# Four dense layers in split float32: one level of Strassen's algorithm in the first three

## What was changed

Blocks have 1,024 rows, as two tiles of 512, and there are four. In each of the first three layers the weights, the input features and the two row tiles form 2 x 2 blocks, and seven products M1 to M7 stand for the eight. A product runs over all its input chunks k, and within each over all its output chunks f (eight banks in layers 1 and 2, four in layer 3). Its weight operand can be a sum of two slabs of 1,024 columns (by VectorE in layer 2, by GpSimd in 1 and 3), its activation operand a sum of two tiles (by VectorE); the sum is split into high and low as before. Activations are kept unsplit, and tiles are split when they are used. Block 0 (five products, and layer 4's slabs) and block 1 (three products) store split slabs to a DRAM tensor, 1 MB each, and later blocks load them. The loops are written out. M4 is followed by M2 in the same banks, M5 by M3, M1 by M7; the rest is joined on VectorE.

```diff
-SQUARES = 8
-TILES_PER_QUAD = 4
-STAGES = 2
+SLAB = 1024
+RAWS = 4
+SLABS = 4
+TILES = 4
+SUMS = 2
+AHEAD = 3
+PRODUCTS = {
+    "M1": (((0, 0), (1, 1)), ALU.add, ((0, 0), (1, 1)), ALU.add),
+    "M2": (((1, 0), (1, 1)), ALU.add, ((0, 0),), None),
+    "M3": (((0, 0),), None, ((0, 1), (1, 1)), ALU.subtract),
+    "M4": (((1, 1),), None, ((1, 0), (0, 0)), ALU.subtract),
+    "M5": (((0, 0), (0, 1)), ALU.add, ((1, 1),), None),
+    "M6": (((1, 0), (0, 0)), ALU.subtract, ((0, 0), (0, 1)), ALU.add),
+    "M7": (((0, 1), (1, 1)), ALU.subtract, ((1, 0), (1, 1)), ALU.add),
+}
+CONTINUES = {"M2": "M4", "M3": "M5", "M7": "M1"}
+SAVED = (("M2", "M5", "M1", "M7", "R1"), ("M4", "M3", "M6"))
...
+    one_by_one = ("M4", "M2", "M5", "M3", "M1", "M7", "M6")
+    in_turn = ("M4", "M5", "M2", "M3", "M1", "M6", "M7")
...
         @block.sync
...
+            def load(g):
+                b, la, i, s = order_of_slabs[g]
+                m = la.order[i]
+                if from_kept[g]:
+                    at = first_save[(la.index, "R1" if la is L4 else m, s)][1]
+                    wait_slot(sp, g)
+                    sp.dma_start(w[:, g % SLABS, :, :].bitcast(F32).rearrange("p a n -> p (a n)"),
+                                 kept[at]).then_inc(kept_loaded[g % SLABS], 16)
+                    return
+                for q, at in zip(raw_no[g], raw_slabs(la, m, s)):
+                    if q >= RAWS:
+                        before, j = slab_of_raw[q - RAWS]
+                        if j == 1:
+                            by, count = join_no[before]
+                            sp.wait_ge(w_joined[by], count)
+                        else:
+                            sp.wait_ge(w_split, split_no[before])
+                    sp.dma_start(stage[:, q % RAWS, :], w_slabs[at]).then_inc(stage_loaded[q % RAWS], 16)
+            def save(g):
...
+                sp.wait_ge(w_split, split_no[g])
+                sp.dma_start(kept[at], w[:, g % SLABS, :, :].bitcast(F32).rearrange("p a n -> p (a n)"))\
+                    .then_inc(kept_stored[g % SLABS], 16)
...
+                if g > 0:
+                    load(g)
+                if g >= 2 and g - 2 in save_no:
+                    save(g - 2)
...
         @block.vector
...
+            def finish(b, la, m):
...
+                for f in range(la.ft):
+                    source = bank_of(b, la, m, f)[:]
+                    x1, x2 = target(la, 0, 0, f), target(la, 1, 1, f)
+                    wait_bank(dve, b, la, m, f)
+                    if m == "M2":
+                        nc.vector.tensor_scalar(x2, source, -1.0, None, ALU.mult).then_inc(m2_negated, 1)
+                    if m == "M5":
+                        dve.wait_ge(m4_copied, joins(b, la, f))
+                        nc.vector.tensor_tensor(x1, x1, source, ALU.subtract).then_inc(m5_taken, 1)
...
+            for n, (b, la, i, k) in enumerate(order_of_tiles):
+                m = la.order[i]
+                for t in sums_at(n):
+                    if t in sum_no:
+                        join_tile(t)
+                if k % la.steps == 0:
+                    g = slab_of(n) + AHEAD
+                    if g in join_no and join_no[g][0] == "dve":
+                        join_slab(dve, nc.vector, g)
+                    if g - 1 in split_no:
+                        split_slab(g - 1)
+                if n + 2 < len(order_of_tiles):
+                    split_tile(n + 2)
+                beside(b, la, m, k)
+                if k == la.kt - 1:
+                    finish(b, la, m)
...
         @block.tensor
...
+                for f in range(la.ft):
...
+                    nc.tensor.matmul(to, wh, hi, start=k == 0 and not on, stop=False, skip_group_check=on)
+                    nc.tensor.matmul(to, wh, lo, start=False, stop=False, skip_group_check=on)
+                    done = nc.tensor.matmul(to, wl, hi, start=False, stop=end, skip_group_check=on)
```

More of the change, by code:

```diff
@@ L33 @@
 N = 512
-SQUARES = 8
-TILES_PER_QUAD = 4
-STAGES = 2
[L37 to L40, removed]
-class Layer:
[L46 to L58, removed]
@@ new lines, with __init__ @@
+CONTINUES = {"M2": "M4", "M3": "M5", "M7": "M1"}
+HALVES = {"R1": 1, "R0": 0}
+SAVED = (("M2", "M5", "M1", "M7", "R1"), ("M4", "M3", "M6"))
+FEATURE_ORDER = ((0, 2, 1, 3), (2, 3, 0, 1))
+class Layer:
+    def __init__(self, index, kt, ft, order, before):
+        self.index, self.kt, self.ft, self.order = index, kt, ft, order
+        self.steps = SLAB // P // ft
+        self.slabs = kt // self.steps
+        n = len(order)
+        own = {"slab": n * self.slabs, "tile": n * kt, "pe": n * (kt - 1 + ft),
+               "join": ft if n == 7 else 0, "w": (4 if n == 7 else 1) * self.slabs, "col": (2 if n == 7 else 1) * ft}
+        self.first = {k: before.get(k, 0) for k in own}
+        self.after = {k: before.get(k, 0) + own[k] for k in own}
@@ new lines, in build, with slab_at, tile_at, slab_of @@
+def build(nc, x, w_slabs, columns, out_bias, out, widths):
+    blocks = x.shape[0]
+    k_in = widths[0] // P
+    tiles = [w // P for w in widths]
+    one_by_one = ("M4", "M2", "M5", "M3", "M1", "M7", "M6")
+    in_turn = ("M4", "M5", "M2", "M3", "M1", "M6", "M7")
+    layers, before = [], {}
+    for i, order in enumerate((one_by_one, one_by_one, in_turn)):
+        layers.append(Layer(i, tiles[i] // 2, tiles[i + 1] // 2, order, before))
+        before = layers[-1].after
+    layers.append(Layer(3, tiles[3], tiles[4], ("R1", "R0"), before))
+    total = layers[-1].after
+    L1, L2, L3, L4 = layers
+    assert [la.ft for la in layers] == [8, 8, 4, 4] and k_in == 4 and total["w"] == w_slabs.shape[0]
+    order_of_slabs = [(b, la, i, s) for b in range(blocks) for la in layers
+                      for i in range(len(la.order)) for s in range(la.slabs)]
+    order_of_tiles = [(b, la, i, k) for b in range(blocks) for la in layers
+                      for i in range(len(la.order)) for k in range(la.kt)]
+    def slab_at(b, la, i, s):
+        return b * total["slab"] + la.first["slab"] + i * la.slabs + s
+    def tile_at(b, la, i, k):
+        return b * total["tile"] + la.first["tile"] + i * la.kt + k
+    def slab_of(n):
+        b, la, i, k = order_of_tiles[n]
+        return slab_at(b, la, i, k // la.steps)
+    def bank_count(b, la, m, f):
+        return b * total["pe"] + la.first["pe"] + la.order.index(m) * (la.kt - 1 + la.ft) + la.kt + f
+    def used(n):
+        b, la, i, k = order_of_tiles[n]
+        if k == la.kt - 1:
+            return bank_count(b, la, la.order[i], la.ft - 1)
+        return b * total["pe"] + la.first["pe"] + i * (la.kt - 1 + la.ft) + k + 1
+    def joins(b, la, f):
+        return b * total["join"] + la.first["join"] + f + 1
+    def halves_done(b, m, f):
+        return (b * 2 + L4.order.index(m)) * L4.ft + f + 1
+    def raw_slabs(la, m, s):
+        if la is L4:
+            return [la.first["w"] + s]
+        return [la.first["w"] + (o * 2 + k) * la.slabs + s for o, k in PRODUCTS[m][0]]
+    def parts(la, m, k):
+        if la is L4:
+            return [(k // L3.ft, HALVES[m], k % L3.ft)]
+        return [(half, r, k) for half, r in PRODUCTS[m][2]]
+    first_save, saves_by = {}, [[0] * SLABS for _ in range(blocks + 1)]
+    from_kept, load_no, save_no, raw_no, split_no, join_no = {}, {}, {}, {}, {}, {}
+    loads, saves, raws, splits, pairs = [0] * SLABS, [0] * SLABS, 0, 0, {"dve": 0, "pool": 0}
+    for g, (b, la, i, s) in enumerate(order_of_slabs):
+        m = la.order[i]
+        key = (la.index, "R1" if la is L4 else m, s)
+        from_kept[g] = first_save.get(key, (blocks, 0))[0] < b
+        if from_kept[g]:
+            loads[g % SLABS] += 1
+            load_no[g] = loads[g % SLABS]
+            continue
+        raw_no[g] = [raws + j for j in range(len(raw_slabs(la, m, s)))]
+        raws += len(raw_no[g])
+        splits += 1
+        split_no[g] = splits
+        if len(raw_no[g]) == 2:
+            by = "dve" if la is L2 else "pool"
+            pairs[by] += 1
+            join_no[g] = (by, pairs[by])
+        if b < len(SAVED) and m in SAVED[b]:
+            first_save[key] = (b, len(first_save))
+            saves[g % SLABS] += 1
+            save_no[g] = saves[g % SLABS]
+            saves_by[b + 1][g % SLABS] = saves[g % SLABS]
+    slab_of_raw = {q: (g, j) for g, qs in raw_no.items() for j, q in enumerate(qs)}
+    sum_no, tile_of_sum = {}, []
+    for n, (b, la, i, k) in enumerate(order_of_tiles):
+        if len(parts(la, la.order[i], k)) == 2:
+            sum_no[n] = len(tile_of_sum)
+            tile_of_sum.append(n)
+    def sums_at(n):
+        late = [t for t in (n + 2, n + 3) if t < len(order_of_tiles)]
+        return [t for t in late if (t == n + 2) == (order_of_tiles[t][1] is L2 and order_of_tiles[t][2:] == (0, 0))]
+    kept = nc.dram_tensor("kept", (len(first_save), P, 2 * SLAB), F32, kind="Internal").ap()
@@ L106, in build @@
-        tiles, chunks = tile, chunk
-        assert tiles == w_tiles.shape[0] and layers[3].quads == 1
```

(218 more changed lines are left out.)

472 lines of the change are left out of this document (273 added, 199 removed).

## The computation

```python
# r_x: (4096, 512); layers 512 -> 2048 -> 2048 -> 1024 -> 512 -> 1, all float32
xw = x @ cross_w
h = x * xw[:, None] + cross_b + x
h = relu(h @ W1.T + b1)
h = relu(h @ W2.T + b2)
h = relu(h @ W3.T + b3)
h = relu(h @ W4.T + b4)
return h @ Wo.T + bo
```

## Baseline

| what | before |
|---|---|
| time, median of 3 runs (lowest to highest) | 2644.04 us (2643.02 to 2644.66) |
| profiled execution: span | 2643.0 us |
| profiled execution: instructions | 32,916 |
| DVE busy, share of the span | 950.9 us, 36% |
| ACT busy, share of the span | 901.6 us, 34% |
| POOL busy | 0.4 us |
| read from DRAM, written | 260.08 MB, 0.02 MB |
| mean rate of the DMA engines | 99 GB/s |

### Its profile

One profiled execution on the slowest core, in us unless ns is written; L12 is line 12 of the kernel. 1 busy time (PEld: TensorE's weight loads), 2 busy tenths in 40 slices (PEclk: granted clock), 3 DMA queues, 4 the chain that ended last, 5 costly groups with the idle time before them and its releaser, 6 DMA issues.

```text
span 2643.0 us, 32916 instructions
## 1 busy us (share of the span) xinstructions
PE 2622.9 (99%) x11552; PEld 2169.7 (82%) x11552; DVE 950.9 (36%) x1028; ACT 901.6 (34%) x1157; POOL 0.4 (0%) x5
## 2 busy tenths in 40 slices
PE   7999999999999999999999999999999999999999
PEld 6888888888888888888888888888888888888887
DVE  5323443234422344223452234522344223442222
ACT  5322353223422335322252333422234333352222
POOL 0000000000000000000000000000000000000000
PEclk9999999999999999999999999999999999999999
DMA  4232332232332223222233222322223222222221
GB/s 136 96 96 96 100 110 100 95 96 95 111 101 98 95 95 109 97 95 95 96 110 97 99 97 95 111 95 96 97 96 115 95 95 95 95 96 95 95 97 54
DMA packets 70888, 260.42 MB, mean 99 GB/s; under 512 B 8010, under 2 KB 8010, under 8 KB 69970
## 3 DMA queue, kind: packets, MB, share of 16 engines
q1 hardware_dynamic: 70866, 260.12, 29.7%
HBM read 260.08 MB, written 0.02 MB: 98 GB/s over the span
## 4 chain that ended last, share of the span: by engine, by line
PE 99%; DVE 0%; DMA 0%; SPq 0%; ACT 0%; issue 0%; DVEq 0%
PE bank L404 33%; PE bank L405 33%; PE bank L406 33%; DMA stage<-w_tiles 0%; PE bank L412 0%; PE bank L413 0%; DVE x_raw L328 0%; SPq L193 0%; DVE w_lo L247 0%; DVE feat_lo L334 0%; DVE relu L323 0%; ACT w_hi L205 0%; DVE acc L268 0%; DVE out_row L352 0%; DVE acc_lo L344 0%
## 5 line engine op out<-in xcount | busy, mean ns | idle before, releaser
L404 PE MATMUL bank<-odd_hi,w_hi 128*128 128x512 f32 x2304 | 896.3, 389 | 0.0
L405 PE MATMUL bank<-odd_lo,w_hi 128*128 128x512 f32 x2304 | 896.3, 389 | 0.0
L406 PE MATMUL bank<-odd_hi,w_lo 128*128 128x512 f32 x2304 | 896.3, 389 | 0.0
L247 DVE TENSOR_TENSOR w_lo<-stage,w_hi 128x1024 fp32r<-128x1024 f32 x480 | 588.0, 1225 | 522.4 <-ACT w_hi L205 488.9
L205 ACT ACTIVATE w_hi<-stage 128x1024 fp32r<-128x1024 f32 x480 | 509.6, 1062 | 602.0 <-PE bank L406 589.6
L218 ACT ACTIVATE relu<-bank,cols 128x512 f32<-128x512 f32 x352 | 242.8, 690 | 1128.7 <-PE bank L406 1128.7
L404 PEld LDWEIGHTS bank<-odd_hi,w_hi 128*128 128x128 f32 x2304 | 432.4, 188 | 90.0
L406 PEld LDWEIGHTS bank<-odd_hi,w_lo 128*128 128x128 f32 x2304 | 432.4, 188 | 89.8
L405 PEld LDWEIGHTS bank<-odd_lo,w_hi 128*128 128x128 f32 x2304 | 432.4, 188 | 89.6
L404 PE MATMUL bank<-even_hi,w_hi 128*128 128x512 f32 x1024 | 398.3, 389 | 0.0
L405 PE MATMUL bank<-even_lo,w_hi 128*128 128x512 f32 x1024 | 398.3, 389 | 0.0
(11 more groups left out here) (34 smaller groups left out, 452.3 us busy)
## 6 DMA issues: line engine op xcount, KB each, us to landing
stage<-w_tiles SPq DMA_DIRECT2D x480, 512.0 KB, 3.3
x_raw<-x SPq DMA_DIRECT2D x7, 1024.0 KB, 6.1
x_raw<-x SPq DMA_DIRECT2D x4, 256.0 KB, 4.2
out<-out_row SPq DMA_DIRECT2D x8, 2.0 KB
cols<-columns SPq DMA_DIRECT2D x1, 28.0 KB, 1.9
bias_out<-out_bias SPq DMA_DIRECT2D x1, 0.0 KB
```

The source lines that it names most:

```text
L247: nc.vector.tensor_tensor(w_lo[:, slot, :], stage[:, slot % STAGES, :], w_hi[:, slot, :].bitcast(F32), ALU.subtract).then_inc(w_split, 1)
L404: nc.tensor.matmul(target[:], wh, hi[:, k, :], start=k == 0, stop=False)
L405: nc.tensor.matmul(target[:], wh, lo[:, k, :], start=False, stop=False)
L406: last = nc.tensor.matmul(target[:], wl, hi[:, k, :], start=False, stop=k == layer.k - 1)
```

## Timing with the edit

Run time went down by 5.9%.

| | before | after |
|---|---|---|
| time, median | 2644.01 us (2643.02 to 2644.66, 4 runs) | 2488.12 us (2484.68 to 2490.99, 4 runs) |
| ratio | 1 | 0.9409 (95% interval 0.9395 to 0.9422) |
| profiled execution: span | 2643.0 us | 2489.2 us |

The account below looks back on a forecast made before the run. TensorE was taken to bound the kernel; 2339 us left after removing matmuls, plus 80, 20, 15, 15 and 18 us of added costs, gave 2487, rounded down to 2475 us, with a range of 2395 to 2565 us.

Parts of the forecast that it names:

- The unrounded sum of the forecast: Whole kernel: 2339 + 80 + 20 + 15 + 15 + 18 = 2487 us, before rounding down to 2475 us.
- The removed matmuls: First three layers, four blocks: 1,344 fewer matmuls at 0.227 us take 305 us off, leaving about 2339 us.
- all that the forecast let pass there: Last two blocks: 257 us of VectorE work per block fits in some 580; kept 1 MB slabs land in about 6 us.
- The two-part slabs of the second layer in the first block: Load, join and split take about 7.8 us per slab, 2.4 us too long; forty slabs, less slack, cost about 80 us.
- Other slabs: Two-part saved slabs of the first block's other layers cost another 20 us; the second block costs 15 us.
- VectorE's work in the short products of the first layer: VectorE's eight joins per short first-layer product cost about 15 us.
- Start and tail: A longer start and tail of the kernel add 18 us.
- The rounding down: Whole kernel: the sum of 2487 us is rounded down to 2475 us, since the waits partly overlap.
- The strongest way to a slower kernel: Each of 84 products holds TensorE up 4 us at its end: 2339 + 336 = 2675 us; chance of slower 0.04.

## Looking back

### Why the prediction was right

The forecast was 2475 us in a range of 2395 to 2565 us; 2488.12 us was measured, from 2644.01 us. The unrounded sum of the forecast, 2487 us, met it closer than its terms deserve, for two of them were wrong in opposite directions.

**The main cause.** TensorE sets the time, and it makes 10,208 matmuls in place of 11,552 at an unchanged 0.2266 us (578.4 us for 2,553 in the third block, 578.6 us for 2,555 in the kernel before). That takes 1,344 x 0.2266 = 305 us off. About 154 us come back in the first two blocks as waits of TensorE and as slower matmuls, 91 us of them in the second layer of the first block (395.8 us, where its 1,344 matmuls need 304.5 us). Of these 91 us 78 are due to one ring of dependences. A slab's two raw halves are loaded when the slab two before it has been split; VectorE joins them, and only behind that join takes the low part that frees the buffers for the next load. With only the order of join and low part exchanged, the kernel took 2395.98 us, and that layer 317.9 us.

**The removed matmuls: right.** The forecast said that taking matmuls away shortens the end directly, by 305 us. The last two blocks run at the pace of the kernel before (1199.6 us for 5,294 matmuls, with the fourth layer of the second block), so all that the forecast let pass there (tiles split on use, joins on VectorE, kept slabs of 1 MB loaded three slabs ahead) is indeed hidden.

**The two-part slabs of the second layer in the first block: right mechanism, two sizes off.** The forecast gave each 7.8 us: 3.3 and 1.6 us for the halves, two passes of 1.225 us, the rest semaphores, and took the same for slabs with and without a save. Without a save it is 7.27 us, less than the 7.35 us of the transfers and passes alone, so the semaphores were put too high. With a save it is 8.68 us: the 1 MB store of an earlier slab is issued right behind the pair of halves (at 186.92 and 187.77 us), and the pair is joined about 6.3 us after its issue in place of 4.9. The forecast worked out 6.3 us for all that a saved slab moves, but left it out of the chain. Of 91 us (80 were forecast) 36 are due to the saves: with none of them in the first block its second layer took 359.4 us.

That the transfers as such were not the limit is shown by the same exchange of order: in the stretch from 155 to 190 us the DMA engines went from 73% busy at 240 GB/s to 100% at 361 GB/s, and TensorE from 131 matmuls to 156. The Trainium skill, "DMA: Bandwidth & Descriptors", Specifications, gives about 358 GB/s as the DRAM's limit per core; the 361 GB/s of that stretch lie close to it, but as a limit the traces do not bear it out: from 500 to 510 us the changed kernel moves 420 GB/s.

**Other slabs: the sum right in the first block by luck, too low in the second.** Joins and saves in the first and third layer of the first block were put at 20 us, VectorE's work in the short products of the first layer at 15 us for all blocks. Measured: 13 + 22 = 35 us in the first block, and under 1 us in the first layer of the three others. That term was misplaced: the first layer's short products cost nothing once their slabs are kept. The second block lost 25 us where 15 were forecast.

**Start and tail: too high.** The forecast added 18 us for a longer start and tail. The first matmul of a layer came at 22.76 us in place of 16.02 us, and after the last one both kernels run on for some 6 us, so 7 us were to be added. Of the 154 us in the blocks some 10 are in the kernel before too: outside its layers' matmuls at full pace it spends 2643.0 - 11,520 x 0.2266 = 33 us, and start and tail are 22 of these. So the new waits are 144 us where 130 were forecast, and the two errors, 14 too low and 11 too high, nearly cancel. The rounding down, for waits that overlap, took 12 us off that were not saved.

**The strongest way to a slower kernel came in a few products only.** It had each of the 84 products (seven in each of three layers, in four blocks) hold TensorE up for 4 us at its end. Three products of the second layer of the first block did, for 10.6, 11.4 and 9.6 us, two of its first layer for 4.0 and 3.9 us, and one of the second block for 2.6 us: 42 us in all, inside the 154. In the last two blocks the windows show no such loss: TensorE goes at full pace from product to product.

**What the forecast did not see: TensorE's clock.** Over the second layer of the first block the mean granted clock is 0.92, and the records hold only two levels, full and half (2.4 and 1.2 GHz). In the waits of that layer it falls, and matmuls after a wait then take nearly twice as long: 12 in a stretch of 5 us, where a stretch at the full clock holds 23 (columns: the stretch, its length, busy time and count of TensorE, of its weight loads, VectorE, ScalarE and GpSimd, the clock, the DMA engines' share, GB/s).

```profile
205.00:210.00 5.00, 5.00 (x12) 3.93 (x13) 0.00 (x0) 0.00 (x0) 0.00 (x0) 0.50 0.85 229
235.00:240.00 5.00, 5.00 (x23) 4.13 (x22) 2.96 (x3) 1.58 (x2) 0.00 (x0) 1.00 0.69 254
```

The Trainium skill, "TensorE: Matmul & The Clock Gate", section "HAM oscillation — how this bites in real kernels", says that waits for transfers between bursts of matmuls bring the array back to half its clock; the trace agrees, with 0.92 here and 1.00 throughout the blocks without waits. TensorE's busy time gives an estimate of the clock's part: about 24 of the 91 us are longer matmuls, the rest standstill. How much of that lengthens the kernel was not separated: where a ring sets the pace of the slabs, a slower TensorE in part only fills time in which it would have waited. With the order exchanged the mean clock of that layer is 0.98.

**Rivals.** VectorE's load is not the cause: it is busy for 206.44 us of 395.8 us there, and for 211.89 us when the layer takes 317.9 us. Nor do ready tiles that stand behind the join in VectorE's order explain it, though 17 of TensorE's 20 waits in that layer (36.0 of 67.6 us) name a tile's low part: with the tile's low part put ahead of the join the kernel took 2484.1 us, and TensorE waited 31.8 us, in 17 waits, for the slab's low part in its place. A rival that was not tested by itself is the place of the passes that free the banks at a product's end, which stand behind the join too (the other 31.6 us). Two things speak against it: over the end of M2 the joins keep their pace (8.29 us from one to the next), and with join and low part exchanged, these passes still behind the join, the same three waits come to 9.0 us.

**Left open.** With the order exchanged some 53 us beyond TensorE's pace remain (14 and 16 us in the first and third layer of the first block, 13 us in its second). A longer staging area, which would open the ring in another way, was not tried, nor an order that frees the banks at a product's end ahead of the join.

### What to carry to other kernels

When work is staged through a few buffers, follow the ring: from the step that frees a buffer, to the load, to the step that uses it, back to the one that frees. Where one engine does both steps, let it free buffers before it waits for the next load; here that order alone was worth 92 us at no more work. When less is multiplied, ask first for the stage in which the operands are made anew: here its feed, and not the average load of an engine, set what was left of the gain.

### What was not expected of the hardware

A half of a slab takes longer to land in the faster kernel: in the median 6.6 us from issue to landing with the low part ahead of the join, 5.7 us as the change was made, 3.3 us before, at 221, 212 and 99 GB/s over the whole kernel. So the landing time of a transfer says little when another can be asked for meanwhile.

VectorE is at times held up beside a join on GpSimd. In the changed kernel VectorE's low part of a slab takes 1.218 us in the median and up to 3.386 us, and a join of two 128 x 1024 halves on GpSimd 2.462 us in the median and up to 5.854 us (shortest, median and longest of one in ns, then the first and last start):

```profile
L439 DVE TENSOR_TENSOR w<-stage,w x148: 1204/1218/3386, 14.2 to 1248.6; 128x1024 fp32r<-128x1024 f32 x148
L264 POOL TENSOR_TENSOR stage<-stage x36: 2343/2462/5854, 13.9 to 1241.6; 128x1024 f32<-128x1024 f32 x36
```

Of VectorE's low parts and joins of slabs and tiles, 17 take over 5% longer than usual (1.23 or 0.69 us), 27 us more in all, and each of the 17 starts while GpSimd is at a join. One from the third layer of the first block (GpSimd's join, then VectorE's low part of a tile, 2.83 us for 0.69 us, which ends 0.55 us after that join):

```profile
620.76 3.13 POOL L264 TENSOR_TENSOR stage<-stage 128x1024 f32<-128x1024 f32 x1 [1.41 <-DMA stage<-w_slabs]
621.61 2.83 DVE L461 TENSOR_TENSOR t_lo<-joined,t_hi 128x512 fp32r<-128x512 f32 x1
```

VectorE's own joins of slabs, all in the second layer, where GpSimd joins none, keep within 1.215 to 1.227 us. How much of the 35 us lost in the first and third layer of the first block is due to this was not tested.
